# A fused attention and expert kernel: log-decay sums from three bf16 parts, and the decay mask set by GpSimd in SBUF

## What was changed

For the chunks 1 to 3 the log decays are split into three bf16 parts whose sum is the fp32 value. GpSimd makes three bf16 products with the triangle in place of one in fp32, and TensorE adds three bf16 matmuls in place of one in fp32. For five of these six groups the second matmul, which put -1e30 into the masked half ahead of the exponential, is left out, and GpSimd zeroes the masked half of `dec` in SBUF after it. The group (1, 0) keeps the mask in the matmul, and chunk 0 is as it was. The first step of `solve` no longer writes column 0, which is copied once ahead of all solves.

```diff
             def log_decays(n, h):
+                if n == 0:
+                    (as before)
+                    return
+                for k in range(PARTS):
+                    ins = pool.tensor_tensor(ldP[h][:, k, :, :], upto[:, :].unsqueeze(1).to_broadcast([P, TILES, P]),
+                                             bc(ldp[:, k, bass.ds(n * B + TILES * h, TILES)], P), ALU.mult)
+                ins.then_inc(att[h]["ldU"], 1)
...
+            def mask(n, h):
+                pool.wait_ge(att[h]["dec"], nth(n))
+                pool.affine_select(out=dec[h][:, :, :], in_=dec[h][:, :, :], compare_op=ALU.is_gt, fill=0.0, base=0,
+                                   pattern=[[0, TILES], [1, P]], channel_multiplier=-1).then_inc(att[h]["masked"], 1)
...
-                    lo = j + 1 if j else 0
+                    lo = j + 1
...
-            pool.wait_ge(ld_ready, 2)
+            pool.wait_ge(ld_parts, 1)
             keys(1, 0)
             keys(1, 1)
             solve(1, 0)
+            mask(1, 1)
             for back, front in zip(order[2:], order[3:]):
                 carried(*back)
                 if front != order[-1]:
                     keys(*order[order.index(front) + 1])
                 solve(*front)
+                if front != order[-1]:
+                    mask(*order[order.index(front) + 1])
...
                 dve.tensor_scalar(s["ld"], s["la"], nega[:, :], None, ALU.mult).then_inc(ld_ready, 1)
+                if p:
+                    dve.wait_ge(ld_ready, p + 1)
+                    link(dve.tensor_copy(ldb[:, lo:hi], s["ld"]))
+                    dve.tensor_copy(ldp[:, 0, lo:hi], ldb[:, lo:hi])
+                    link(dve.tensor_tensor(s["la"], s["ld"], ldb[:, lo:hi], ALU.subtract))
+                    link(dve.tensor_copy(ldb[:, lo:hi], s["la"]))
+                    dve.tensor_copy(ldp[:, 1, lo:hi], ldb[:, lo:hi])
+                    dve.tensor_tensor(ldp[:, 2, lo:hi], s["la"], ldb[:, lo:hi], ALU.subtract).then_inc(ld_parts, 1)
...
             def att_lt(n, h, bk):
-                dve.wait_ge(a["dec"], nth(n))
+                if late_mask(n, h):                      # every group from (1, 1) on
+                    dve.wait_ge(a["masked"], masks(n, h))
+                else:
+                    dve.wait_ge(a["dec"], nth(n))
...
             def att_d(n, h, bk):
+                for k in range(PARTS if n else 0):
+                    ins = pe.matmul(bank[bk[0]][:, :], after_b[:, :], ldP[h][:, k, :, :].rearrange("p t c -> p (t c)"),
+                                    start=(k == 0), stop=(late_mask(n, h) and k == PARTS - 1))
+                if late_mask(n, h):
+                    ins.then_inc(a["D_ps"], 1)
+                    return
                 pe.matmul(bank[bk[0]][:, :], ident_b[:, :], far_b[:, :].unsqueeze(1).to_broadcast([P, TILES, P]),
                           start=False, stop=True).then_inc(a["D_ps"], 1)
```

More of the change, by code:

```diff
@@ L121, in preln_layer @@
         ldU = [sb(f"ldU{h}", [P, TILES, P]) for h in range(H)]
+        ldP = [sb(f"ldP{h}", [P, PARTS, TILES, P], BF16) for h in range(H)]
+        ldp = sb("ldp", [P, PARTS, G])
+        ldb = sb("ldb", [P, G], BF16)
+        after_b = sb("after_b", [P, P], BF16)
         wkt = [sb(f"wkt{h}", [P, TILES, D]) for h in range(H)]
@@ L205, in preln_layer @@
         exp_in, exp_out = sem("exp_in"), sem("exp_out")
+        ld_parts = sem("ld_parts")
         ld_ready, cum_ps, cols_ready = sem("ld_ready"), sem("cum_ps"), sem("cols_ready")
@@ L210, in preln_layer @@
         att = [{k: sem(f"att{h}_{k}") for k in
-                ("wkx", "ldU", "wkT_ps", "wkt", "gq_ps", "D_ps", "dec", "V_ps", "V", "WS_ps", "Q_ps", "Qs", "based",
+                ("wkx", "ldU", "masked", "wkT_ps", "wkt", "gq_ps", "D_ps", "dec", "V_ps", "V", "WS_ps", "Q_ps", "Qs", "based",
                  "R", "LT", "intra", "X0", "T5_ps", "T5", "C5_ps", "X5", "VA_ps", "top", "LV_ps", "R2", "VN_ps", "vnew", "SN_ps", "S",
@@ L271, in preln_layer @@
         LAST = (N - 1, H - 1, E - 1)
+        FIRST_MASKED = (1, 1)
+        late_mask = lambda n, h: (n, h) >= FIRST_MASKED
+        masks = lambda n, h: n if h else n - 1
         dn = lambda n, h, e, i: tl((DOWN[1], *ATT)[i])[:, i, :] if (n, h, e) == LAST else tl(DOWN[e % 2])[:, i, :]
@@ L415, in _ @@
             pool.memset(ident_b[:, :], 0.0)
+            pool.wait_ge(tri_ready, 1)
             pool.memset(far_b[:, :], 0.0)
@@ L420, in _ @@
                                pattern=[[-1, P]], channel_multiplier=1)
+            pool.tensor_copy(after_b[:, :], after[:, :])
             pool.affine_select(out=far_b[:, :], in_=far_b[:, :], compare_op=ALU.is_gt, fill=-FAR, base=0,
@@ L445, in log_decays @@
             def log_decays(n, h):
-                pool.tensor_tensor(ldU[h][:, :, :], upto[:, :].unsqueeze(1).to_broadcast([P, TILES, P]),
-                                   bc(sc["ld"][:, bass.ds(n * B + TILES * h, TILES)], P), ALU.mult).then_inc(att[h]["ldU"], 1)
+                if n == 0:
+                    pool.tensor_tensor(ldU[h][:, :, :], upto[:, :].unsqueeze(1).to_broadcast([P, TILES, P]),
+                                       bc(sc["ld"][:, bass.ds(n * B + TILES * h, TILES)], P), ALU.mult).then_inc(att[h]["ldU"], 1)
+                    return
[3 more added lines that the diff above has]
+                ins.then_inc(att[h]["ldU"], 1)
             def keys(n, h):
@@ L492, in solve @@
                 pool.nop().then_inc(solved, 1)
+            pool.wait_ge(unit_in, 16)
+            link(pool.tensor_copy(Yb[:, :, 0:1], unit[:, :, 0:1]))
             solve(0, 1)
             pool.wait_ge(rkT_sb, N * H)
-            pool.wait_ge(ld_ready, 2)
+            pool.wait_ge(ld_parts, 1)
             keys(1, 0)
@@ L1367, in att_d @@
                     pe.wait_ge(a["wkt"], nth(n))
-                pe.matmul(bank[bk[0]][:, :], after[:, :], ldU[h][:, :, :].rearrange("p t c -> p (t c)"),
-                          start=True, stop=False)
+                if n == 0:
+                    pe.matmul(bank[bk[0]][:, :], after[:, :], ldU[h][:, :, :].rearrange("p t c -> p (t c)"),
+                              start=True, stop=False)
+                for k in range(PARTS if n else 0):
[4 more added lines that the diff above has]
+                    return
                 pe.matmul(bank[bk[0]][:, :], ident_b[:, :], far_b[:, :].unsqueeze(1).to_broadcast([P, TILES, P]),
```

## What the kernel has to compute

```python
log_decay = -jnp.exp(A_log)[None, None, :] * jax.nn.softplus(jnp.einsum('btd,hd->bth', x, W_alpha) + dt_bias)
cum = jnp.cumsum(log_decay, -1)
L_mask = jnp.tril(jnp.exp(jnp.tril(cum[..., :, None] - cum[..., None, :])))
M = jnp.tril(-(wk_scaled @ jnp.swapaxes(wk, -1, -2)) * L_mask, -1)
A = solve_triangular(eye - M, jnp.broadcast_to(eye, M.shape), lower=True, unit_diagonal=True)
intra = jnp.tril(rk @ jnp.swapaxes(wk, -1, -2) * L_mask, -1)
# per chunk, in order:
v_new = A_i @ vsc_i - A_i @ wkd_i @ S
o_i = rkd_i @ S + intra_i @ v_new
S = ced_i[..., None, None] * S + wkp_i @ v_new
# then, on x + attention, a layer norm and eight experts: relu(x @ W1 + b1) @ W2 + b2, gated by a top-p softmax
```

## Where the time went without the edit

| | |
|---|---|
| median of 3 runs | 514.58 us (514.45 to 514.64) |
| profiled execution, its own time | 514.25 us |
| its span in the profile | 512.5 us |
| TensorE, matmuls | 486.8 us busy, 95% of the span |
| VectorE | 433.5 us, 85% |
| ScalarE | 421.5 us, 82% |
| GpSimd | 211.2 us, 41% |
| mean granted TensorE clock | 0.993 of full speed |
| chain that ended last, by engine | PE 69%, DVE 22%, issue 5%, ACT 4%, DMA 1% |

### Its profile

The page is one execution under the profiler, slowest core; times in us unless marked ns, Lnnn a source line. Parts: engine busy times, 40 slices in busy tenths (PEclk is TensorE's granted clock), DMA queues, the critical chain, the costliest instruction groups (busy, mean ns, idle before and its releaser), DMA issues.

```text
span 512.5 us, 13556 instructions
## 1 busy us (share of the span) xinstructions
PE 486.8 (95%) x5019; PEld 377.0 (74%) x5019; DVE 433.5 (85%) x1222; ACT 421.5 (82%) x787; POOL 211.2 (41%) x496
## 2 busy tenths in 40 slices
PE   7978988997999999999999999999998999999997
PEld 6867956775777777777877777777776788676775
DVE  5877789897997898898988899789879887888776
ACT  1585898896887889788888888889988988799994
POOL 7007730884078704882088506880388210000000
PEclk9889999999999999999999999999999999999999
DMA  7922212000200020100100020002000000000000
GB/s 200 308 78 80 63 31 47 3 22 12 48 22 22 8 53 1 43 3 17 42 22 22 12 48 22 22 3 59 1 22 1 12 2 22 1 3 1 22 3 21
DMA packets 32733, 18.24 MB, mean 36 GB/s; under 512 B 9884, under 2 KB 30748, under 8 KB 32668
## 3 DMA queue, kind: packets, MB, share of 16 engines
q1 hardware_dynamic: 32224, 17.19, 12.5%
q10 hardware_dynamic: 444, 0.20, 0.1%
HBM read 12.27 MB, written 5.12 MB: 34 GB/s over the span
## 4 chain that ended last, share of the span: by engine, by line
PE 69%; DVE 22%; issue 5%; ACT 4%; DMA 1%; DVEq 0%
PE bank L1559 25%; PE bank L1576 24%; DVE hp L1191 6%; DVE x_all L1168 2%; ACT hp L674 2%; DVE rk L1074 2%; PE bank L1473 2%; PE bank L1466 1%; PE bank L1480 1%; ACT w1f L670 1%; PE bank L1460 1%; PE bank L1318 1%; PE bank L1387 1%; PE bank L1444 1%; PE bank L1436 1%
## 5 line engine op out<-in xcount | busy, mean ns | idle before, releaser
L1559 PEld LDWEIGHTS bank<-w2p,hp 128*128 128x128 f16 x3072 | 190.4, 98 | 75.6 <-issue 13.5
L1559 PE MATMUL bank<-w2p,hp 128*128 128x128 f16 x3072 | 212.5, 219 | 10.5 <-DVE x_all L1168 8.3
L1191 DVE TENSOR_TENSOR hp<-w1f,hp 128x512 f16<-128x512 f32 x256 | 178.6, 698 | 44.4 <-ACT hp L674 41.7
L670 ACT ACTIVATE w1f<-bank,b1s 128x512 f32<-128x512 f32 x256 | 176.8, 690 | 47.1 <-PE bank L1576 35.7
L1576 PE MATMUL bank<-xp,w1p 128*128 128x512 f16 x768 | 207.6, 379 | 1.5 <-ACT hp L674 1.3
L674 ACT ACTIVATE hp<-bank,b1s 128x512 f16<-128x512 f32 x256 | 176.0, 688 | 0.0
L491 POOL TENSOR_TENSOR Yb<-Yb,Yt 128x120 f32<-128x120 f32 (+14 forms) x210 | 87.8, 418 | 16.4
L1576 PEld LDWEIGHTS bank<-xp,w1p 128*128 128x128 f16 x768 | 66.6, 98 | 37.8 <-ACT hp L674 3.8
L489 POOL TENSOR_TENSOR Yt<-Zb,Yb 128x120 f32<-128x120 f32 (+14 forms) x210 | 85.2, 406 | 16.5
L1168 DVE SCALAR_TENSOR_TENSOR x_all<-bank,gates,x_all 128x128 f32<-128x128 f32 x256 | 86.9, 342 | 1.1 <-PE bank L1559 0.7
L463 POOL TENSOR_TENSOR x_all<-Qs,x_all 128x512 f32<-128x512 f32 x6 | 8.5, 1422 | 127.2 <-ACT x_all L540 127.2
(11 more groups left out here) (233 smaller groups left out, 557.3 us busy)
## 6 DMA issues: line engine op xcount, KB each, us to landing
Zb<-lt_blocks SPq DMA_DIRECT2D x7, 512.0 KB, 4.5
x_all<-in_L_attn_out_dram SPq DMA_DIRECT2D x4, 512.0 KB, 6.2
w1f<-in_L_ffn_W_dram SPq DMA_DIRECT2D x1, 2048.0 KB, 13.0
w2f<-in_L_ffn_W_dram SPq DMA_DIRECT2D x8, 256.0 KB, 6.8
rk_rows<-rk SPq DMA_DIRECT2D x8, 256.0 KB, 2.3
out_dram<-x_all SPq DMA_DIRECT2D x7, 256.0 KB, 2.3
wkt<-rk_rows SPq DMA_DIRECT2D x6, 256.0 KB, 2.7
lt_blocks<-LT SPq DMA_DIRECT2D x28, 16.0 KB, 1.5
```

Source lines behind the costliest of these rows:

```text
L670: act.activation(hf[u % 2], bank[UP[u % 2]][:, :], ACT.Relu, bias=b1s[:, e, c:c + 1], scale=H_SCALE).then_inc(m["hf"], 1)
L1191: dve.tensor_tensor(hp[e % 2][:, 1, c, :], hf[u % 2], hp[e % 2][:, 0, c, :], ALU.subtract).then_inc(m["hlo"], 1)
L1559: ins = pe.matmul(dn(n, h, e, i), hp[e % 2][:, a, c, i * P:(i + 1) * P], w2p[:, w, e, c, :], start=(c == 0 and j == 0), stop=(c == FB - 1 ...
```

## Expected

TensorE was taken to set the pace for most of slots 1 to 4. From 514.6 us, 1.5 us of lasting gain was subtracted and 0.2 us preamble delay added: 513.3 us, range 511.9 to 515.2 us.

## Measured

Run time went up by 1.4%.

| | before | after |
|---|---|---|
| median | 514.52 us (513.91 to 514.64, 4 runs) | 521.59 us (519.25 to 523.49, 4 runs) |
| ratio to before, 95% interval | | 1.0138 (1.0095 to 1.018) |
| profiled execution, its own time | 514.25 us | 521.38 us |
| its span | 512.5 us | 519.5 us |
| VectorE busy | 433.5 us | 443.9 us |

A forecast was written before the change was run, and what follows sets the result against it.

The forecast's parts named there:

- GpSimd gets two more products ... and a select: On GpSimd ahead of each solve: two more 1.07 us products and a select of about 0.7 us, against 4.8 us margin.
- The two sums in slot 0 counted for nothing: Slot 0, two of six changed sums: the chain runs mostly over VectorE there, so no gain was counted.
- The bf16 sums save 0.49 us in each of four slots, and three quarters last: TensorE, slots 1 to 4: bf16 sums save 0.49 us per slot, 1.95 us over four, of which 1.5 us lasts.
- The mask comes in time, with some 1.5 us left: GpSimd's mask behind solve: needs 2.8 us of the 4.8 us before LT, so in time by some 1.5 us.
- The split costs 0.2 us in the preamble: VectorE, preamble: six small operations, estimated 1.2 us, against 1.08 us idle waiting for ScalarE; about 0.2 us delay.
- The way to end slower: shared accesses make the products twice as long and the mask late: GpSimd products and select double, mask about 1 us late in four slots: about 517 us; slower by over 0.2%: 0.14.

## Looking back

### Why the prediction was wrong

I forecast 513.3 us, faster by 1.3 us, and 521.59 us were measured, slower by 7.1 us. **The main cause: the two more GpSimd products of each group make VectorE wait, as its operations with two inputs in SBUF were held up by GpSimd operations that read SBUF, and VectorE lies on the chain where the products are made.** With one product in place of three the changed kernel took 512.47 us; the old kernel with two more products that nothing reads took 522.82 us, against 513.95 us beside them. With a GpSimd operation of about that length (2.23 us) that only writes, the low part kept its 0.68 us, and the old kernel took 517.95 us: part of VectorE's work, a multiplication by a scalar, waited for that one too.

- *"GpSimd gets two more products ... and a select", with a margin of 4.8 us.* This is the step that failed. I priced the products in GpSimd's own time only, held against its margin, and put nothing on VectorE. The sum lacks a term of 2.9 us in slot 0 (the low-part operations took 1.42 and 1.52 us in place of 0.69, and TensorE then waited 2.67 us) and of 3.9 us in slots 1 to 4 (1.09, 1.09, 0.59 and 1.09 us; in slot 1 the low part took 1.31 us in place of 0.68, and the operation on 128x32 behind it 1.02 us in place of 0.44).
- *The two sums in slot 0 counted for nothing.* Their gain did not show there, but their products cost the most there. I took the bf16 gain as the only effect of a group, and called slot 0 a stretch where the chain runs over VectorE, which was the very reason to ask what the change does to VectorE. With chunk 1 put back on fp32 the kernel took 516.46 us.
- *The bf16 sums save 0.49 us in each of four slots, and three quarters last.* The gain was right, 0.48 us at each of the four sums. Less of it lasted: 0.20 us was given back within the slot in the changed kernel, and 0.15 to 0.17 us in the run with one product, so about three fifths to two thirds were left.
- *The mask comes in time, with some 1.5 us left.* Right: the select took 0.63 us and was done 1.7 us before `LT` began in each of slots 1 to 4. With the mask alone moved the kernel took 514.8 us, 0.2% more than before (interval 0.02% to 0.42%), with the saved 0.21 us to be seen in each of four slots and a stretch at lower TensorE clock in slot 0 against it, in the profiled run.
- *The split costs 0.2 us in the preamble.* The number is near by luck. The split itself cost nothing: VectorE's next operation began 1.31 us after the last one ahead of the split, and 1.32 us in the kernel before. The first units of slot 0 lost 0.28 us in the two runs that had the split and no extra products there, as GpSimd started its products a microsecond later and the second one then met a low-part operation (0.97 us in place of 0.69). That is the term that failed above, at one product.
- *The way to end slower: shared accesses make the products twice as long and the mask late.* The shared access was named, but laid on GpSimd. Twelve of the eighteen products took 1.03 to 1.07 us and six 1.48 to 1.49 us, and the mask was not late: the select was done 1.7 us before its reader began. It was VectorE that waited.

The rows that would have told it stood in the trace of the kernel before: under the one product from 146.10 to 147.17 us, a VectorE operation on 128x32 elements began at 146.31 and took 0.92 us, where its neighbour of the same size took 0.18 us, and in slot 3 a low-part operation took 1.06 us beside a product that took 1.49 us. Three such products in a row are three such waits.

TensorE's clock has the smaller part, and its size is less settled. In the profile of after it fell twice in slot 0, to a mean of 0.61 of full speed over four us and of 0.76 and 0.82 over eight, for 1.13 and 1.65 us, and unit 0 of slot 0 began 1.66 us earlier than in the profile of before, a difference of which the clock may be a part. Without these three the steps at the products (3.16 + 3.86 us) less the sums (1.92 us) and with the small rest (0.81 us given back, -0.06) make 5.85 us. Runs at full clock say the same: with the three parts but the mask left in the matmul the kernel took 519.46 us at a mean granted clock of 1.000, where the kernel before took 512.76 and 513.01 us, so 6.4 to 6.7 us more, and the mask's gain of 0.15 us in each of four slots is missing in that. The one run of the changed kernel with the highest mean clock, 0.995, took 519.25 us, 4.7 us above the median before. Whether the longer waits made the falls more frequent is not shown: the run with one product had a fall of 1.64 us at the same place without the extra products.

### What to carry to other kernels

Work moved to GpSimd is not free because GpSimd is idle: look at which VectorE operations run beside it, and whether they have two inputs in SBUF or are a `tensor_scalar` from SBUF to SBUF; if VectorE is on the chain there, GpSimd's reading costs time on the chain. Here two more products of 1.07 us cost 1.1 us of it in a slot, and four where VectorE was busiest cost 2.9 us. Before counting on it, find one such overlap in the trace of the kernel before and compare the length of the VectorE operation there with its usual one. A saving of 0.5 us on TensorE did not pay for two more GpSimd operations of 1.07 us there.

### What the runs showed of the hardware

- A VectorE operation with two inputs in SBUF that met a GpSimd product of 128x512 ended shortly behind the product: one of 0.68 us ended 0.55 us behind it (and took 1.31 us), two of 0.18 us ended 0.06 and 0.04 us behind it (0.92 and 1.02 us). One with its tile input in PSUM kept its 0.34 us.
- GpSimd's product of 128x512 took 1.03 to 1.07 us with bf16 output as with fp32 output; it took 1.48 to 1.49 us where a VectorE operation on 128x512 with two SBUF inputs was under way when it began, in the kernel before too (slot 3).
- A GpSimd operation that only writes (memset, 2.23 us) left VectorE operations with two SBUF inputs alone (0.68 and 0.18 us), but stopped a `tensor_scalar` of 32 columns until its end (1.16 us).
- Three bf16 matmuls of 512 columns took 0.65 us of TensorE, and one in fp32 0.92 us (1.13 less the mask's 0.21).
- TensorE's granted clock stayed at 1.00 after waits of 3.02 and 3.08 us in two runs, and was lower after waits of 2.93, 3.00 and 3.19 us at the same place in others. After a wait of 2.67 us at the start of slot 0 it fell in one run and stayed in another. The length of the wait alone did not decide it.
